# Where four images' query, key and value features are made: all ahead of the attention steps, or images 2 and 3 in one block each inside them

## The edit

The preparation ahead of the steps now covers images 0 and 1. Image 2 is prepared in one block at step 70 and image 3 at step 118: each engine works off all of the image's jobs there, before its part of that step. The input of image b is loaded after the output of image b - 2 is stored; its statistics are taken in steps 61 to 64 (or 109 to 112), the normalisation is done in steps 66 to 69 (or 114 to 117), two tiles a step. The two rotary terms get a buffer of their own, and the operands have three slots instead of four. The residual's load moves from step 12 to step 26 of an image.

```diff
-SLOTS = 4
+SLOTS = 3
...
-PREPARE = [("modr", 0), ("modc", 0)]
-for b_ in range(B):
-    if b_ == 0:
-        PREPARE += [("xt", 0, c, f) for c in range(NC) for f in range(2)]
-    PREPARE += [("lat", b_, c) for c in range(NC)]
-    PREPARE += [("rope", b_, k) for k in (2, 3)]
-    if b_ == 0:
-        PREPARE += [("modr", 1), ("modr", 2), ("modc", 1)] + [("gate", b) for b in range(B)]
-    if b_ + 1 < B:
-        PREPARE += [("xt", b_ + 1, c, f) for c in range(NC) for f in range(2)]
-    else:
-        PREPARE += [("nat", p, a) for p in range(4, 8) for a in range(PAIRS)]
-    PREPARE += [("feat", b_, n) for n in range(4)]
-    PREPARE += [("val", b_, h) for h in range(2)]
-    if b_ == B - 2:
-        PREPARE += [("nat", p, a) for p in range(4) for a in range(PAIRS)]
-for p_ in range(8, LEAD):
-    PREPARE += [("nat", p_, a) for a in range(PAIRS)]
-    if p_ == NS:
-        PREPARE += [("tmax", 0)]
+FIRST = 2
+
+
+def inputs_of(b):
+    return [("xt", b, c, f) for c in range(NC) for f in range(2)]
+
+
+def latents_of(b):
+    return [("lat", b, c) for c in range(NC)] + [("rope", b, k) for k in (2, 3)]
+
+
+def features_of(b):
+    return [("feat", b, n) for n in range(4)] + [("val", b, h) for h in range(2)]
+
+
+def pieces_of(first, last):
+    return [("nat", p, a) for p in range(first, last) for a in range(PAIRS)]
+
+
+PREPARE = [("modr", 0), ("modc", 0)] + inputs_of(0) + latents_of(0)
+PREPARE += [("modr", 1), ("modr", 2), ("modc", 1)] + [("gate", b) for b in range(B)]
+PREPARE += inputs_of(1) + features_of(0) + latents_of(1) + pieces_of(0, 4) + features_of(1) + pieces_of(4, NS)
+PREPARE += [("tmax", 0)] + pieces_of(NS, LEAD)
+
+PREPARE_AT = G * NS + 22
+NORMALISE_AT = 9
+STATS_STEPS = NT // 2
+
+
+def prepare_at(t):
+
+    b, r = divmod(t - PREPARE_AT, G * NS)
+    return b + FIRST if r == 0 and 0 <= b < B - FIRST else None
+
+
+def later_jobs(b):
+    return inputs_of(b) + latents_of(b) + features_of(b)
...
+RESIDUAL_AT = 26
...
+        rope_terms_sb = sb("rope_terms_sb", [P, 2, 2, S])
+        x_hats = (x, out_nat, x, x)
+        h_ts = (out_t[:], probs[:, 0].rearrange("p (f c) n -> p f (c n)", f=2), out_t[:], out_t[:])
...
-                if b >= 2:
-                    sp.wait_ge(act_full, ACT_NO["xt", b - 2, NC - 1, 1] + 1)
-                sp.dma_start(x_hats[b % 2][:], d["x"][b].rearrange("(t p) e -> p t e", p=P)).then_inc(x_loaded[b % 2], 16)
+                if b >= FIRST:
+                    sp.wait_ge(x1_stored, 32 * (b - 1))
+                sp.dma_start(x_hats[b][:], d["x"][b].rearrange("(t p) e -> p t e", p=P)).then_inc(x_loaded[b % 2], 16)
...
-            load_x(2)
-            load_x(3)
             for n in range(4):
                 store_parts(0, n)
             load_operands(0)
@@ -338,10 +358,8 @@
             for n in range(4, 8):
                 store_parts(0, n)
             load_operands(2)
-            load_operands(3)
-            for b in range(1, B):
-                for n in range(8):
-                    store_parts(b, n)
+            for n in range(8):
+                store_parts(1, n)
...
+                if prepare_at(t) is not None:
+                    for k in range(8):
+                        store_parts(prepare_at(t), k)
...
-                if t % (G * NS) == NS and t < NSTEP:
+                if t < NSTEP and t % (G * NS) == RESIDUAL_AT:
                     b = t // (G * NS)
                     if b == 0:
-                        sp.wait_ge(act_full, ACT_NO["xt", 2, NC - 1, 1] + 1)
+                        sp.wait_ge(act_full, ACT_NO["xt", 0, NC - 1, 1] + 1)
+                    elif b + 1 < B:
+                        sp.wait_ge(act_full, ACT_NO["xt", b + 1, NC - 1, 1] + 1)
                     else:
                         sp.wait_ge(x1_stored, 32 * b)
                     sp.dma_start(x[:], d["x"][b].rearrange("(t p) e -> p t e", p=P)).then_inc(res_loaded, 16)
+                if finish_at(t - 1, PROJ_AT[3]) is not None and finish_at(t - 1, PROJ_AT[3]) + 2 < B:
+                    load_x(finish_at(t - 1, PROJ_AT[3]) + 2)
...
-            for b in range(B):
+            def prepare(b):
                 rope_sum(b, 2)
                 rope_sum(b, 3)
-                for n in range(4):
+                for n in range(8):
                     lo_part(b, n)
-                if b + 2 < B:
-                    inverse_deviation(b + 2)
-                for n in range(4, 8):
-                    lo_part(b, n)
+
+            for b in range(FIRST):
+                prepare(b)
...
+                if prepare_at(t + 4) is not None:
+                    inverse_deviation(prepare_at(t + 4))
+                if prepare_at(t) is not None:
+                    prepare(prepare_at(t))
...
-            for job in PREPARE:
-                if job[0] == "xt":
-                    evacuate_x(*job[1:])
-                if job[0] == "lat":
-                    gelu_latents(*job[1:])
-                if job[0] == "feat":
-                    gelu_features(*job[1:])
-                    if job[2] == 3:
-                        for n in range(4, 8):
-                            gelu_rope(job[1], n)
+            def prepare(jobs):
+                for job in jobs:
+                    if job[0] == "xt":
+                        evacuate_x(*job[1:])
+                    if job[0] == "lat":
+                        gelu_latents(*job[1:])
+                    if job[0] == "feat":
+                        gelu_features(*job[1:])
+                        if job[2] == 3:
+                            for n in range(4, 8):
+                                gelu_rope(job[1], n)
+
+            prepare(PREPARE)
...
+                    prepare(later_jobs(prepare_at(t)))
                 for h in range(GH):
                     if t < NSTEP:
                         exponential(t, h)
...
+            def input_statistics(b, tiles):
+
                 dve.wait_ge(x_loaded[b % 2], 16 * (b // 2 + 1))
-                for t in range(NT):
-                    last = nc.vector.bn_stats(stats[:, t, :], x_hat[:, t, :])
+                for t in tiles:
+                    last = nc.vector.bn_stats(stats[:, t, :], x_hats[b][:, t, :])
                 last.then_inc(stats_chain, 1)
-                dve.wait_ge(stats_chain, 2 * b + 1)
+
+            def input_variance(b):
+
+                dve.wait_ge(stats_chain, STATS_STEPS * (b + 1) + b)
                 for t in range(NT):
                     last = nc.vector.bn_aggr(mean_var[:, b % 2, t, :], stats[:, t, :])
                 last.then_inc(stats_chain, 1)
-                dve.wait_ge(stats_chain, 2 * b + 2)
+                dve.wait_ge(stats_chain, (STATS_STEPS + 1) * (b + 1))
                 nc.vector.tensor_scalar(rstd[:, b % 2, :], mean_var[:, b % 2, :, 1], EPS, None,
                                         ALU.add).then_inc(var_ready, 1)
 
-            def normalise_input(b):
-                x_hat = x_hats[b % 2]
+            def normalise_input(b, tiles):
                 dve.wait_ge(rstd_ready, b + 1)
-                for t in range(NT):
-                    nc.vector.tensor_scalar(x_hat[:, t, :], x_hat[:, t, :], mean_var[:, b % 2, t, 0:1],
+                for t in tiles:
+                    nc.vector.tensor_scalar(x_hats[b][:, t, :], x_hats[b][:, t, :], mean_var[:, b % 2, t, 0:1],
                                             rstd[:, b % 2, t:t + 1], ALU.subtract, ALU.mult).then_inc(xhat_ready, 1)
+
+            def layer_norm(b):
+                for k in range(STATS_STEPS):
+                    input_statistics(b, range(2 * k, 2 * k + 2))
+                input_variance(b)
...
+                for k in range(STATS_STEPS):
+                    if prepare_at(t + NORMALISE_AT - k) is not None:
+                        input_statistics(prepare_at(t + NORMALISE_AT - k), range(2 * k, 2 * k + 2))
+                    if prepare_at(t + STATS_STEPS - k) is not None:
+                        normalise_input(prepare_at(t + STATS_STEPS - k), range(2 * k, 2 * k + 2))
+                if prepare_at(t + STATS_STEPS + 1) is not None:
+                    input_variance(prepare_at(t + STATS_STEPS + 1))
+                if prepare_at(t) is not None:
+                    prepare(later_jobs(prepare_at(t)))
                 for a in range(PAIRS):
```

More of the change, by code:

```diff
@@ L168, in fill_order @@
     for t in range(NSTEP + TAIL):
+        if prepare_at(t) is not None:
+            for job in later_jobs(prepare_at(t)):
+                (act if job[0] in ("xt", "lat", "feat") else dve).append(job)
         for a in range(PAIRS):
@@ L236, in stage_a @@
         proj = sb("proj", [P, 2, 2, E])
-        x_hats = (x, out_nat)
-        h_ts = (out_t[:], probs[:, 0].rearrange("p (f c) n -> p f (c n)", f=2))
+        rope_terms_sb = sb("rope_terms_sb", [P, 2, 2, S])
+        x_hats = (x, out_nat, x, x)
+        h_ts = (out_t[:], probs[:, 0].rearrange("p (f c) n -> p f (c n)", f=2), out_t[:], out_t[:])
```

(76 more changed lines are left out.)

## The program it belongs to

```python
h = layernorm(x) * (1 + ca) + sa
cq  = gelu(h @ wq + bq);   q_c = cq @ wqc + bqc;   q_r = rope(h @ wqr + bqr)
ckv = gelu(h @ wkv + bkv); k_c = ckv @ wkc + bkc;  k_r = rope(h @ wkr + bkr)
v = ckv @ wv + bv
q, k = gelu(concat(q_c, q_r)), gelu(concat(k_c, k_r))
attn = softmax(causal(q @ k.T * scale))            # per image and head
x = x + ga * ((attn @ v) @ wo + bo)
x = x + gb * moe_ffn(layernorm(x) * (1 + cb) + sb)
```

## Baseline

| what | value |
|---|---|
| median of 3 runs | 1305.53 us (1291.48 to 1308.51) |
| the profiled execution's own time | 1286.2 us |
| its span | 1284.2 us |
| TensorE busy | 1118.3 us, 87% |
| VectorE, ScalarE, GpSimd busy | 725.2, 488.1, 348.5 us |

### Its profile

The page is one execution under the profiler, slowest core; times in us unless marked ns, Lnnn a source line. Parts: engine busy times, 40 slices in busy tenths (PEclk is TensorE's granted clock), DMA queues, the critical chain, the costliest instruction groups (busy, mean ns, idle before and its releaser), DMA issues. The chain is left out here.

```text
span 1284.2 us, 18268 instructions
## 1 busy us (share of the span) xinstructions
PE 1118.3 (87%) x6796; PEld 648.1 (50%) x6796; DVE 725.2 (56%) x1156; ACT 488.1 (38%) x1013; POOL 348.5 (27%) x269
## 2 busy tenths in 40 slices
PE   5735978999999999999999988448998998999997
PEld 2313433444444444444444432226876877778786
DVE  5443667666666665676665640155655566555543
ACT  2123524666655555566655665100211211102110
POOL 1224531010012000110002000166554555554554
PEclk9776875999999999999999996867999999999999
DMA  6177421331134222142231000232203113032020
GB/s 227 63 166 182 178 92 74 58 65 37 28 67 100 51 52 49 37 83 51 51 67 51 2 2 1 73 117 99 96 20 115 66 49 115 0 115 82 17 100 17
DMA packets 54475, 93.63 MB, mean 73 GB/s; under 512 B 6820, under 2 KB 38180, under 8 KB 53380
## 3 DMA queue, kind: packets, MB, share of 16 engines
q1 hardware_dynamic: 51908, 90.90, 26.4%
q10 hardware_dynamic: 2496, 1.78, 0.4%
HBM read 66.70 MB, written 25.30 MB: 72 GB/s over the span
## 5 line engine op out<-in xcount | busy, mean ns | idle before, releaser
L641 DVE TENSOR_REDUCE top<-ps_attn 128x2 f32<-128x1024 f32 (+3 forms) x384 | 352.4, 955 | 154.3 <-PE ps_attn L840 113.2
L519 ACT ACTIVATE probs<-ps_attn 128x512 f32<-128x512 f32 (+3 forms) x768 | 337.7, 491 | 241.2 <-PE ps_attn L868 190.1
L1407 PE MATMUL ps_ffn<-h_parts,w_in 128*128 128x512 f32 x960 | 242.9, 403 | 4.5 <-DVE hidden L1299 4.4
L1407 PEld LDWEIGHTS ps_ffn<-h_parts,w_in 128*128 128x128 f32 x960 | 179.5, 193 | 44.7 <-DVE hidden L1299 5.8
L864 PE MATMUL ps_attn<-op_q,op_k 50*128 50x512 f32 (+3 forms) x768 | 170.2, 440 | 20.6 <-ACT probs L519 16.9
L836 PE MATMUL ps_attn<-op_k,op_q 48*128 48x512 f32 (+3 forms) x768 | 161.2, 436 | 13.7 <-DVE top L641 5.4
L1191 ACT ACTIVATE act_g<-ps_ffn 128x512 f32<-128x512 f32 x80 | 47.9, 599 | 320.0 <-PE ps_ffn L1407 320.0
L887 PE MATMUL ps_attn<-probs,v 128*17 128x512 f32 (+3 forms) x1536 | 166.3, 506 | 0.0
L426 POOL TENSOR_TENSOR x<-x,proj 128x512 f32<-128x512 f32 x16 | 20.4, 1274 | 468.1 <-DVE proj L688 468.1
L1407 PE MATMUL ps_ffn<-w_out,hid_parts 128*128 128x256 f32 x960 | 138.1, 297 | 7.8 <-POOL hid_parts L1139 7.8
L1299 DVE TENSOR_TENSOR hidden<-ps_ffn,act_g 128x512 f32<-128x512 f32 x80 | 55.2, 690 | 157.9 <-POOL act_g L1131 132.8
(11 more groups left out here) (132 smaller groups left out, 858.5 us busy)
## 6 DMA issues: line engine op xcount, KB each, us to landing
qk_parts<-parts SPq DMA_DIRECT2D x32, 512.0 KB, 2.8
share<-combine_d SPq DMA_DIRECT2D x8, 2048.0 KB, 7.2
op_k<-qk_parts SPq DMA_DIRECT2D x96, 128.0 KB, 4.4
op_q<-qk_parts SPq DMA_DIRECT2D x96, 128.0 KB, 4.6
x<-in_x SPq DMA_DIRECT2D x6, 1024.0 KB, 6.9
x<-x SPq DMA_DIRECT2D x8, 512.0 KB, 3.2
x_b<-x SPq DMA_DIRECT2D x8, 512.0 KB, 5.6
res<-x SPq DMA_DIRECT2D x8, 512.0 KB, 4.9
```

The costliest lines, as they stand in the source:

```text
L519: nc.scalar.activation(probs[:, t % PB, h, 0:w], ps[:, act_bank(job), 0:w], ACT.Exp, scale=float(HD) ** -0.5).then_inc(act_done, 1)
L641: nc.vector.tensor_reduce(top[:, n % 2, kc, :, a * NT + i], ps[:, dve_bank(job):dve_bank(job) + 2, 0:width(s)], AX.X, ALU.max).then_inc(dv ...
L1407: last = nc.tensor.matmul(dst, stationary(a), moving(c), start=start and k == 0, stop=stop and k == 2, skip_group_check=True)
```

## Forecast, written ahead of the run

Ahead of the steps the GELU, difference, store chain and SyncE's operand loads were taken to bind, inside them TensorE. Sum: 1305.5 - 62 + 93 = about 1336 us; leaning to 1330, range 1295 to 1356.

## On the chip

Change in run time: +2.8%.

The kernel takes 1334.46 us, the median of 4 executions (1323.49 to 1341.93), beside 1307.02 us (1291.48 to 1317.83) for the kernel before: ratio 1.0281, 95% interval 1.0221 to 1.0341. It is slower. The ratio is formed over executions in the chip's fast state alone, so it is not the quotient of these two medians, which is 1.021. The profiled execution took 1341.93 us, its span 1340.0 us. The two profiled executions lie at opposite ends (this one is the slowest of four, that of before, 1286.2 us, is quicker than all timed ones), so the gap of the two spans, 55.8 us, is larger than that of the medians.

A forecast was written before the change was run, and what follows sets the result against it.

The forecast's parts named there:

- What the shorter preparation saves: Ahead of the steps: with only images 0 and 1 prepared there, the first step starts near 144 us instead of 206.01, saving 62.
- What a block costs: In the steps, for image 2 and again for image 3: a block takes 43 us less 2.5 of step work, about 41.
- the rotary projections end 16 us into it: In a block on TensorE: transposes, latents and rotary projections, with ScalarE's evacuations between them, end some 16 us in.
- the last GELU 25.5 us later: In a block on ScalarE: the last GELU ends 25.5 us behind the rotary projections; eight tiles pass two buffers and their stores.
- TensorE stands near 16 us on full banks: In a block: TensorE has some 10 us of features, values and step work, then stands near 16 us before the exponentials.
- The clock, and the statistics in the steps: For each image: 4 us for the clock falling after TensorE's idle time, 1.5 us for the statistics in the steps.
- The sum's baseline: The time of the kernel before from which the forecast subtracts the saving and adds both images' price: 1305.5 us.
- The other way, a block at 28 us: In the blocks: GELUs and stores run quicker, TensorE stands under 5 us, kernel near 1300 us or lower; no own chance given.

## Afterwards

### Why the prediction was right

The prediction was 1330 us for a measured 1334.46, slower by over 2% as its likeliest case (0.50). The main cause of the measured outcome is the waiting and the work that came into steps in which TensorE was already full. Each of the two images, prepared in one block in program order, lengthens the steps by 42 us, while the preparation ahead of the steps gets only 63.5 us shorter for both. The blocks alone so lose 20 us (83.5 against 63.5); low clock and statistics around them take 33 us more in the profile. With all work for images 2 and 3 left out, the steps took 598.9 us, in the kernel before 599.0, in the changed kernel 718.3.

- **What the shorter preparation saves.** It was put at 62 us, by adding estimates for the pieces that remain behind image 0. The terms as written add up to a first step at 142 us; 144 was taken. The first step started at 142.5 instead of 206.0 us: 63.5. With all work for images 2 and 3 left out it started at 144.9 us and the span was 61.1 us shorter.
- **What a block costs.** It was put at 41 us: the rotary projections end 16 us into it (measured 13.6), the last GELU 25.5 us later (24.6), TensorE stands near 16 us on full banks (5.71 and 11.21, together 16.9). Measured: 41.9 and 41.6 us, of which TensorE idles for about 17, does the image's own matmuls for about 20 at full clock, and loses 4 to 5 to the low clock. The reason given was that the step's exponentials queue behind eight GELU tiles that pass through two buffers and their stores. It is shown for the 11.21 us: with four of the eight tiles moved behind the exponentials and nothing else changed, TensorE stood for 6.4 us in each block, a block cost 28.2 us (38.8 and 39.2 in the profile without the statistics, which has the full queue and enters the blocks at full clock as well), and the kernel took 1320.47 us. With a third buffer for the stored parts TensorE stood 4 us less in each block, and the blocks cost 35.9 and 38.6 us.
- **The clock, and the statistics in the steps.** This term was mis-sized. It was put at 4 and 1.5 us for each image, 11 together. In the profile the steps around the blocks alone take 32.6 us more (12.8 and 7.3 ahead of the blocks, 7.3 and 5.2 behind them), and steps far from them another 3.4, mostly low clock. The statistics and the normalisation are 1.1 us for each image of it where the clock stays full. Low clock is so the largest single part of the steps' growth in the profile, some 43 of 119.3 us (an estimate: the growth less idle time, the images' own matmuls and the statistics). The prediction let the clock fall only behind TensorE's idle time in the block. In the trace it was at the low level 38 us ahead of the first block, from step 62 on, and stayed there up to the block although TensorE was busy for 29.28 of 29.40 us. With the statistics and the normalisation left out, those steps kept the pace and, but for 1.5 us, the clock of the kernel before, and the kernel took 1321.85 us.
- **Why the total held all the same.** By the profiles the steps grew by 119.3 us, not by 93, and the span by 55.8, not by 31. The medians differ by 27 us. The profiled execution of the kernel before is 21 us quicker than its median, at a mean granted clock of 0.920; that of the kernel after is 7 us slower than its own, at 0.876, and the quickest of its four, 1323.49 us, ran at 0.894. The sum's baseline was the median, not the profiled execution, and a typical execution has less of the loss that the profiles set side by side show. So the median's agreement with the sum hides the mis-sized term and is in part luck. How much of the term a typical execution has was not separated, as only profiled executions have a trace by steps.
- **The other way, a block at 28 us.** The strongest case against the forecast was that TensorE stands under 5 us in each block, a block costs 28 us and the kernel ends near 1300 us; that time leaves the clock out. The kernel with four tiles moved came near this case, with 6.4 us and 28.2 us, and took 1320.47 us: each block brought 10 to 12 us in the steps behind it as well, by TensorE's waits and the low clock.
- **What was not the cause.** Three slots for the operands, loads that come 8 instead of 20 steps ahead of their use, and the residual's load in step 26 cost nothing: without the images' work the steps took what they took before.

What stays open is what decides, from one execution to the next, whether the clock falls in the steps with the statistics. It fell ahead of both blocks in two profiles that had them there and in neither in a third, although TensorE's wait of 0.4 us for VectorE is in all three.

### What to carry to other kernels

Moving work out of a stage with idle engines into one where TensorE is full pays only for what overlaps there: a chain over several engines and stores, put down as one block in program order, brings its waits along, and here 42 us inside replaced some 32 us outside for each image. Half of those 42 us are TensorE's own work, which no order of the pieces would take away. What can be won back are the waits: take the tiles that the bound engine doesn't need out of the queue that it waits for (here ScalarE's), and count the table loads and the waits that come up elsewhere. A chain cut finely enough to fit between the steps' own instructions on every engine was not tried. A stage that runs at full clock without idle time has the clock to lose as well, and a price worked out at full clock is a lower bound: in this profile the low clock cost some 43 us, the waits in the blocks 34.5.

### What the runs showed of the hardware

- The granted clock went from full (2.4 GHz) to half (1.2 GHz) at 342.58 us, at the end of a wait of 0.42 us on TensorE, and stayed at half for 41 us, in steps in which the engine was busy 99.6% of the time (29.28 of 29.40 us). Behind the same wait, 0.40 to 0.42 us, ahead of image 3's block and in two other profiles the clock stayed at full, for 12 us or up to the block. It came back 2.8 us after the block's 128-row transposes had begun (0.0 to 3.5 us after them in the four blocks that were entered at half clock). It fell again in the 5.71 us that TensorE stood idle in the block, and stayed low for another 41 us, of which the steps 71 to 75 had TensorE busy for 20.80 of 20.80 us.
- Low clock does not double the time of the steps: steps 63 to 68 took 29.4 us at half clock, 18.3 us in the kernel before, and 19.1 us at full clock with the same statistics and normalisation on VectorE (in the run with four tiles moved).
- A switch from GELU to the exponential on ScalarE took 1.31 us from the end of the one to the start of the other, of which the table load is 1.28.
- The same program's executions differ with the mean granted clock: with images 2 and 3 left out, 1223.15 us at 0.924 and 1243.07 us at 0.902.
